# Gated cross-attention and routed feed-forward: single-row operands, a later copy of wo, and reordered VectorE steps

## The edit

- The vectors of ones and of the mask, and bv, were rows of 128-partition buffers padded with zeros; they become operands of one partition. The padding memsets and a wait before the load of bv go.
- The four one-column matmuls of v_col come before the transposes of wk, and the single warm-up matmul behind them becomes three. The other one moves from before the transposes of wk to behind them.
- In step 1 VectorE builds VB after smax(1, 1) and no longer before it.
- The transposes of wo come after query(2), their copy on ScalarE after the query's copies. The narrow products with wo and the first two routing logits go to bank A and no longer to bank T1; transpose_P(1, 1) waits for the copy of wo and no longer for the logits, and transpose_O(0), which writes bank A, waits for them.
- In step NT-3 the router's steps are no longer finished before norm.

```diff
--- before.py
+++ after.py
@@ -161,9 +161,9 @@
         wr4 = {n: stage("W1", 512).rearrange("p (k d) -> p k d", k=2) for n in ("wk", "wq", "wv", "wo")}
         for n in ("wk", "wv"):
             wT[n] = stage("W1", 512).rearrange("p (k d) -> p k d", k=2)
-        rows = PT1[:, 0:3, :].rearrange("p c n -> p (c n)")
-        row, first = rows[0:1, :], PT1[:, 3, :]
-        bvr = PT[0][:, 0:2, :].rearrange("p c n -> p (c n)")
+        bvr = stage("W1", D, 1)
+        one_row = stage("W1", 128, 1)
+        row = PT1[0:1, 0:3, :].rearrange("p c n -> p (c n)")
         scr = stage("W1", 320)
         selv = stage("W2", NC * 128, LK)
         bmask = stage("W2", NC * 51)
@@ -461,8 +461,7 @@
             for lo, v in ((0, bq), (2, bk)):
                 e.dma_start(brow[lo:lo + 2, :].rearrange("m (r x) -> m r x", r=4),
                             v.rearrange("(r m x) -> m r x", r=4, m=2)).then_inc(d["bqk"], 16)
-            e.wait_ge(g["dve_ones"], 4)
-            e.dma_start(bvr[0:1, :], bv.rearrange("(o d) -> o d", o=1)).then_inc(d["bv"], 16)
+            e.dma_start(bvr, bv.rearrange("(o d) -> o d", o=1)).then_inc(d["bv"], 16)
             e.memset(powers[:, 0:1], -0.5).then_inc(g["pool_own"], 1)
             own.up()
             e.memset(powers[:, 1:2], -1.0).then_inc(g["pool_own"], 1)
@@ -677,11 +676,6 @@
                         copy_XX(n + 1)
                     copy_PT(n - 1, 2)
                     exp(n, 1)
-                if n == 1:
-                    e.wait_ge(g["pe_wT"], 4)
-                    e.wait_ge(g["act_tg"], 1)
-                    e.activation(wT["wo"][:, :, 0:D], bank["T1"].rearrange("p (k d) -> p k d", k=2), ACT.Copy,
-                                 scale=tg[:, 0:1]).then_inc(g["act_wT"], 1)
                 if n + 1 < NT:
                     query(n + 1)
                 if n >= 3:
@@ -693,11 +687,15 @@
                 if n >= 3:
                     gate_exp(n - 3)
                 if n == 1:
+                    e.wait_ge(g["pe_wT"], 4)
+                    e.wait_ge(g["act_tg"], 1)
+                    e.activation(wT["wo"][:, :, 0:D], bank["T1"].rearrange("p (k d) -> p k d", k=2), ACT.Copy,
+                                 scale=tg[:, 0:1]).then_inc(g["act_wT"], 1)
                     e.wait_ge(g["pe_wT"], 5)
                     e.wait_ge(g["pe_lg"], 2)
-                    e.activation(wT["wo"][:, :, D:DX], bank["T1"][:, 0:16].rearrange("p (k d) -> p k d", k=2),
-                                 ACT.Copy, scale=tg[:, 0:1]).then_inc(g["act_wT"], 1)
-                    e.activation(boR[:, :], bank["T1"][:, 16:24], ACT.Copy, scale=tg[:, 0:1]).then_inc(g["act_wT"], 1)
+                    e.activation(wT["wo"][:, :, D:DX], pA[:, 256:272].rearrange("p (k d) -> p k d", k=2), ACT.Copy,
+                                 scale=tg[:, 0:1]).then_inc(g["act_wT"], 1)
+                    e.activation(boR[:, :], pA[:, 272:280], ACT.Copy, scale=tg[:, 0:1]).then_inc(g["act_wT"], 1)
             r_of = {}
 
             def regs(s):
@@ -948,7 +946,7 @@
                 e.bn_aggr(mv2[:, j, 0:2], st[:, j, 0:6]).then_inc(g["dve_mv2"], 1)
 
             def x_logits(i):
-                a = bank["T1"][:, 24 + 8 * i:32 + 8 * i] if i < 2 else bank["T1"][:, 0:E]
+                a = pA[:, 280 + 8 * i:288 + 8 * i] if i < 2 else bank["T1"][:, 0:E]
                 e.wait_ge(g["pe_lg"], max(i + 1, 2))
                 e.wait_ge(g["pool_sd"], i + 1)
                 if i == 0:
@@ -1139,10 +1137,7 @@
                     g["dve_first"], 1)
 
             e.memset(onesb[:, :], 1.0).then_inc(g["dve_ones"], 1)
-            e.memset(PT1[:, 0:4, :], 0.0).then_inc(g["dve_ones"], 1)
-            e.wait_ge(g["dve_ones"], 2)
-            e.memset(first[0:1, :], 1.0).then_inc(g["dve_ones"], 1)
-            e.memset(bvr, 0.0).then_inc(g["dve_ones"], 1)
+            e.memset(one_row, 1.0).then_inc(g["dve_ones"], 1)
             e.memset(vm[:, 18:19], 1.0 / D).then_inc(g["dve_ones"], 1)
             e.memset(taken[:, E:9], 0.0).then_inc(g["dve_ones"], 1)
             e.memset(capped[:, 0:1], 0.0).then_inc(g["dve_ones"], 1)
@@ -1213,9 +1208,9 @@
                 next(gated_row, None)
                 if n >= 2:
                     resid(n - 2)
+                t = smax(n, 1)
                 if n == 1:
                     value_blocks()
-                t = smax(n, 1)
                 next(row_stats, None)
                 ssub(n, 1, t)
                 if n == 0:
@@ -1239,8 +1234,6 @@
                 if n + 2 < NT:
                     normed1(n + 2)
                 next(routed, None)
-                if n == NT - 3:
-                    together(routed)
                 next(normal, None)
                 next(routed, None)
                 next(normal, None)
@@ -1599,6 +1592,8 @@
                     e.wait_ge(g["act_P"], 2 * i + 2)
                     if i == 0:
                         e.wait_ge(g["dve_VB"], 1)
+                    elif i == 1:
+                        e.wait_ge(g["act_wT"], 4)
                     else:
                         e.wait_ge(g["dve_xg"], i + 1)
                         if i == NT - 3:
@@ -1632,6 +1627,8 @@
             def transpose_O(i):
                 e.wait_ge(g["dve_On"], i + 1)
                 e.wait_ge(g["act_Q"], 2 * min(i + 2, NT - 1) + 1)
+                if i == 0:
+                    e.wait_ge(g["dve_xg"], 2)
                 if i == NT - 1:
                     e.wait_ge(g["act_OT"], NT - 1)
                 transpose(pA[:, 0:128], On[:, 0:128])
@@ -1646,7 +1643,7 @@
                 t.then_inc(g["pe_pr"], 1)
 
             def x_logit_out(i):
-                return bank["T1"][:, 24 + 8 * i:32 + 8 * i] if i < 2 else bank["T1"][:, 0:E]
+                return pA[:, 280 + 8 * i:288 + 8 * i] if i < 2 else bank["T1"][:, 0:E]
 
             def route(i):
                 if i >= 2:
@@ -1686,21 +1683,21 @@
                 for k in range(2):
                     t = transpose(pA[:, 160 * k + LK * b:160 * k + LK * b + LK], ctxs[0:LK, b, 128 * k:128 * k + 128])
             t.then_inc(g["pe_ctxT"], 1)
-            e.wait_ge(g["dve_ones"], 3)
+            e.wait_ge(g["dve_ones"], 2)
             e.wait_ge(g["dve_row"], 2)
-            e.matmul(v_all, first, rows[:, 0:B * LK], start=True, stop=True).then_inc(g["pe_all"], 1)
+            e.matmul(v_all, one_row, valid_row, start=True, stop=True).then_inc(g["pe_all"], 1)
             e.wait_ge(g["dve_row"], 8)
-            e.matmul(pS[:, 1, 0:9 + B * LK], first, rows[:, B * LK:2 * B * LK + 9], start=True, stop=True).then_inc(
+            e.matmul(pS[:, 1, 0:9 + B * LK], one_row, row[:, B * LK:2 * B * LK + 9], start=True, stop=True).then_inc(
                 g["pe_all"], 1)
+            for b in range(B):
+                e.matmul(v_col[:, b:b + 1], valid_row[:, LK * b:LK * b + LK], one_row[:, 0:1], start=True,
+                         stop=True).then_inc(g["pe_vcol"], 1)
+            weight("wk", "T0")
             warm(1, pS[:, 3, :])
-            weight("wk", "T0")
             weight("wq", "T1")
             e.wait_ge(d["bqk"], 32)
             transpose(pS[:, 2, 0:4], brow).then_inc(g["pe_bq"], 1)
-            for b in range(B):
-                e.matmul(v_col[:, b:b + 1], rows[:, LK * b:LK * b + LK], first[:, 0:1], start=True,
-                         stop=True).then_inc(g["pe_vcol"], 1)
-            warm(1, pS[:, 3, :])
+            warm(3, pS[:, 3, :])
             e.wait_ge(g["act_wT"], 1)
             e.wait_ge(g["dve_ck"], 4)
             for m in range(2):
@@ -1740,7 +1737,7 @@
                     e.wait_ge(d["bv"], 16)
                     e.wait_ge(g["act_wT"], 3)
                     for b in range(B):
-                        e.matmul(pB[0:LK, 256 * b:256 * b + 256], first[:, 0:LK], bvr, start=(b == 0), stop=True,
+                        e.matmul(pB[0:LK, 256 * b:256 * b + 256], one_row[:, 0:LK], bvr, start=(b == 0), stop=True,
                                  skip_group_check=True)
                     for b in range(B):
                         for k in range(2):
@@ -1759,9 +1756,6 @@
                         transpose_x(n + 1)
                     transpose_P(n - 1, 2)
                     attend(n - 1, range(8 if n > 1 else NC))
-                if n == 1:
-                    e.wait_ge(g["act_PT"], 2)
-                    weight("wo", "T1")
                 if n + 1 < NT:
                     if n >= 1:
                         e.wait_ge(g["act_PT"], 3 * n)
@@ -1778,13 +1772,15 @@
                                      start=(k == 0), stop=(k == 1))
                     t.then_inc(g["pe_ln"], 1)
                 if n == 1:
-                    e.wait_ge(g["act_wT"], 4)
+                    e.wait_ge(g["act_PT"], 2)
+                    weight("wo", "T1")
+                    e.wait_ge(g["act_Q"], 5)
                     for k in range(2):
                         for m in range(2):
-                            e.matmul(bank["T1"][:, 8 * k:8 * k + 8], wr4["wo"][:, m, 128 * k:128 * k + 128],
```

(3 more changed lines are left out.)

## What the kernel has to compute

```python
# x: (2, 1024, 256), ctx: (2, 77, 256), 16 heads of 16
xn = layernorm(x)
Q = xn @ wq.T + bq;  K = ctx @ wk.T + bk;  V = ctx @ wv.T + bv
probs = softmax(where(causal | mask, -inf, Q K^T / 4))       # 77 keys
x = x + tanh(g_xattn) * ((probs @ V) @ wo.T + bo)
xt = layernorm(x)
p = softmax(xt @ Wr + br);  idx = argmax(p);  gate = max(p)  # 8 experts
h = relu((layernorm(xt) * ln_g + ln_b) @ W1[idx] + b1[idx])   # 256 -> 1024, one expert a token
out = x + tanh(g_ffn) * gate * (h @ W2[idx] + b2[idx])
```

## The kernel as it stood

| what | value |
|---|---|
| median of 3 executions | 283.76 us (283.53 to 285.03) |
| profiled execution, its own time | 285.03 us |
| its span | 282.9 us |
| TensorE busy | 273.5 us (97%) |
| VectorE busy | 203.0 us (72%) |
| ScalarE busy | 166.5 us (59%) |
| TensorE's share of the chain that ended last | 85% |

### Profiler output for the unedited kernel

The page is one execution under the profiler, slowest core; times in us unless marked ns, Lnnn a source line. Parts: engine busy times, 40 slices in busy tenths (PEclk is TensorE's granted clock), DMA queues, the critical chain, the costliest instruction groups (busy, mean ns, idle before and its releaser), DMA issues.

```text
span 282.9 us, 7380 instructions
## 1 busy us (share of the span) xinstructions
PE 273.5 (97%) x2376; PEld 242.5 (86%) x2376; DVE 203.0 (72%) x686; ACT 166.5 (59%) x444; POOL 135.2 (48%) x259
## 2 busy tenths in 40 slices
PE   8999999999999999999999899999999999999993
PEld 4879899999899999997798789999878789988992
DVE  6589579888888888878869956795455627533554
ACT  2435467777677777666594645785437535443551
POOL 3344045777877778545776422443211342222322
PEclk9999799999999999999999979999999999999999
DMA  7999996010103454644333130412201111310112
GB/s 210 266 316 372 373 380 219 36 41 38 39 11 115 178 201 170 196 147 158 111 114 115 32 123 21 113 67 63 66 29 59 52 30 56 96 59 21 61 42 75
DMA packets 19693, 34.43 MB, mean 122 GB/s; under 512 B 2392, under 2 KB 14486, under 8 KB 19643
## 3 DMA queue, kind: packets, MB, share of 16 engines
q1 hardware_dynamic: 15369, 21.26, 23.3%
q0 software_dynamic: 4128, 12.49, 13.6%
q10 hardware_dynamic: 146, 0.07, 0.1%
HBM read 27.45 MB, written 6.75 MB: 121 GB/s over the span
## 4 chain that ended last, share of the span: by engine, by line
PE 85%; DVE 4%; DMA 4%; POOL 2%; issue 2%; ACT 0%; DVEq 0%; POOLq 0%; ACTq 0%
PE pS L1853 21%; PE pB L1923 11%; PE pB L1627 10%; PE pT L1540 7%; PE pB L1645 6%; PE pB L1928 5%; PE pA L1540 4%; PE pS L1583 4%; PE pA L1563 3%; PE pT L1563 2%; PE pT L1655 2%; DMA rows_dram<-pay 2%; DMA zin<-rows_dram,idxg 1%; DMA W2s<-in_ctx_dram 1%; PE pT L1898 1%
## 5 line engine op out<-in xcount | busy, mean ns | idle before, releaser
L1853 PE MATMUL pS<-znf,W1c 128*128 128x128 f32 x576 | 72.8, 281 | 0.4 <-issue 0.4
L1853 PEld LDWEIGHTS pS<-znf,W1c 128*128 128x128 f32 x576 | 68.6, 195 | 3.7 <-issue 3.0
L457 POOL DMA_INDIRECT out_dram<-yo,idxs x17 | 17.3, 1020 | 76.8 <-DVE yo L1334 65.7
L744 ACT ACTIVATE hA<-pS,b1s 128x128 f32<-128x128 f32 x72 | 20.5, 368 | 35.1 <-PE pS L1853 33.9
L1627 PE MATMUL pB<-VB,PT 128*128 128x51 f32 (+1 forms) x320 | 39.0, 270 | 0.2 <-DVE xs L939 0.2
L1923 PE MATMUL pB<-W2p,hT 128*128 128x512 f32 x136 | 38.9, 407 | 0.2 <-DVE ticks L1343 0.2
L1627 PEld LDWEIGHTS pB<-VB,PT 128*128 128x128 f32 (+1 forms) x320 | 38.1, 192 | 0.6 <-issue 0.6
L1303 DVE TENSOR_SCALAR hA<-pS,b1s 128x128 f32<-128x128 f32 x72 | 20.3, 345 | 19.2 <-PE pS L1853 15.8
L604 ACT ACTIVATE Pb<-Pb 128x616 f32<-128x616 f32 x32 | 23.0, 718 | 15.2 <-DVE Pb L913 15.2
L755 ACT ACTIVATE hT<-hA 128x512 fp32r<-128x512 f32 x36 | 23.0, 641 | 13.0 <-DVE hA L1303 12.9
L440 POOL DMA_INDIRECT zin<-rows_dram,idxg x21 | 22.4, 1068 | 11.4 <-issue 5.3
(11 more groups left out here) (278 smaller groups left out, 533.5 us busy)
## 6 DMA issues: line engine op xcount, KB each, us to landing
W1s<-in_L_ffn_W_dram SPq DMA_DIRECT2D x8, 1024.0 KB, 10.1
W2s<-in_L_ffn_W_dram SPq DMA_DIRECT2D x8, 1024.0 KB, 11.5
rows_dram<-pay POOLq DMA_DIRECT2D x16, 260.0 KB, 2.5
xs<-in_x_dram SPq DMA_DIRECT2D x3, 512.0 KB, 6.4
W2s<-in_sel_dram SPq DMA_DIRECT2D x1, 385.0 KB
zin<-rows_dram,idxg POOLq DMA_INDIRECT x21, 3.7
out_dram<-yo,idxs POOLq DMA_INDIRECT x17
W1s<-in_L_xattn_wk_dram SPq DMA_DIRECT2D x1, 256.0 KB, 3.2
```

What stands on the lines that cost most here:

```text
L1853: t = e.matmul(pS[:, 2 * (s % 2) + n, 128 * c:128 * c + 128], W1c[k][n][:, 128 * c:128 * c + 128], znf[s % 2][:, 128 * k:128 * k + 128], s ...
```

## Forecast, written ahead of the run

TensorE, almost never idle from 4 us on, was taken to bound both places changed. Additions of 0.4 + 0.6 + 0.3 + 0.5 = 1.8 us, less some overlap, plus a chance of a delayed rate rise, gave 285.4 us, range 284.0 to 286.8.

## Measured

Change in run time: +0.62%.

The kernel after took 284.09 us (median of 20 executions, 281.54 to 286.68), the kernel before, in 20 executions of the same comparison, 281.81 us (280.33 to 291.05). The ratio is 1.0062 with a 95% interval of 1.0034 to 1.0091: slower by 1.75 us (0.0062 of 281.81). The profiled execution of after took 284.67 us; its span is 282.9 us, as long as that of before. The medians and spans hide what happened, because both contain stretches in which TensorE runs at half its clock, and these fall differently from one execution to the next.

What follows compares the result with a forecast made beforehand.

Steps and rivals of the forecast that it cites:

- Direction: Whole kernel: slower by over 0.5% given 0.60, within 0.5% 0.33, faster by over 0.5% 0.07.
- The three waits: Attention loop: transpose_P(0,1) waits for VB 0.6 us, transpose_O(0) for routing logits 0.3, ranks(0) for the one-hot 0.5.
- The level: Whole kernel: 285.4 us, range 284.0 to 286.8, from 1.8 us of additions less some overlap.
- the other side: Clock dip avoided and rate rising one K projection earlier: about 2 us back, 283.4 us or less; no separate chance given.
- The prologue: Before the K projection: two more warm-up matmuls cost 0.87 us, the later start gives 0.47 back, 0.4 net.
- the memsets, the removed wait and the narrower operands: Prologue: almost nothing off TensorE, as one-row matmuls keep their columns; VectorE's memsets end long before 3.88 us.

Runs made afterwards that it cites:

- the loop's part of the change alone: Kernel before with VB late, wo and its products later in bank A, no early router finish, prologue as before: 284.14 us against 283.15, ratio 1.0036.
- the one-hot rows late alone: Kernel before, changed only so that the router's steps are not finished early in step 13: 283.19 us against 283.14, ratio 1.0020.
- the prologue's part alone: Kernel before, its loop kept, with one-row operands, v_col before wk, one and three warm-up matmuls: 283.37 us against 283.15, ratio 1.0002.
- the VB wait alone: Kernel before, changed only so that VectorE builds VB after smax(1,1): 283.50 us against 283.14, ratio 1.0008.

## Afterwards

### Why the prediction was right in direction and wrong in level and in parts

**The main cause.** The change adds three waits of TensorE in the attention loop, which put it 1.8 us behind, on an engine that has no slack there. In the profile of the changed kernel the transposes of the probabilities wait 0.74 us for VB, which VectorE now builds behind a reduction of 0.8 us; the first output transpose waits 0.44 us for the routing logits that share its bank; the ranks wait 0.45 us for the one-hot rows and start 0.6 us later. Side by side with the kernel before they are steps of 0.7, 0.5 and 0.6 us. With the loop's part of the change alone all three were there, and the kernel was slower: the ratio was 1.0036 (1.0003 to 1.0069), and the span times the mean granted clock rose by 2.32 us (1.77 to 2.83), against 1.82 us (1.33 to 2.29) for the whole change. With the one-hot rows late alone the step was 0.6 us in the trace, but the timed executions did not resolve it: by span times clock 0.30 us (-0.27 to 0.90) against the kernel before in the same comparison. That the waits are there and what they cost TensorE is shown. That they are the whole of the measured loss is not: the prologue's part alone, without any of them, came out 1.18 us (0.19 to 2.07) higher by span times clock.

**Direction.** The forecast was slower, as measured (ratio 1.0062, 1.0034 to 1.0091), by the reasoning that only what makes TensorE wait counts. That held.

**The three waits.** They were forecast at 0.6, 0.3 and 0.5 us, read from the rows of before, and came out at 0.7, 0.5 and 0.6. Each was 0.1 to 0.2 us too small: the releasing instruction was priced by its own end, without the time until the waiting engine starts (0.14 us behind the logits, 0.10 us behind the one-hot rows).

**The level: wrong.** The forecast was 285.4 us, and 284.09 us lies at the lower edge of its range. The step that failed is that 283.76 us, the median of three executions, was taken as the time of the kernel before; 285.4 us was that plus 1.6. The median over twenty was 281.81 us. Two of the first three executions, at 283.76 and 285.03 us, lay above 15 of the twenty. The profiled execution even showed why, two stretches of half clock, a late rise of TensorE's rate and two waits for issue, and this was read as a chance for the other side and not as a flaw of the starting number. Against 281.81 us the forecast of 285.4 is a rise of 1.3%, twice the measured 0.62%. Chance had a part on both sides: in three later comparisons the medians of the kernel before were 283.15, 283.14 and 282.69 us, so 281.81 was low in its turn, and the changed kernel, run again, was at a ratio of only 1.0017 (0.9981 to 1.0053). That the forecast rise of 1.6 us lies next to 1.75 us is partly luck as well, since the waits were priced 0.4 us too low and the clock was left out of the sum.

**The prologue: wrong as a constant.** It was priced at 0.87 us for two warm-up matmuls less 0.47 us, since the rate of TensorE was taken to rise at a fixed time near 10.4 us. It rises at another time from profile to profile. In the profiled execution of after it had not risen when the second half of the K projection began (0.98 us for its four matmuls, 0.69 in before), and the first scores were 1.32 us late, not 0.4. With the prologue's part alone the rate had risen before 5 us; the K projection then began at 8.13 us, as in the run with the old prologue and the changed loop, and the two added matmuls cost nothing. By the ratio the prologue alone cost 0.02% (-0.33% to +0.38%). What it costs on average, between 0 and the 1.2 us that its span times clock suggests, stays open. So does whether it moves the odds of an early rise: four of five profiles with padded operands had one, and one of five with one-row operands.

**The term that was missing: what the clock gives back.** The forecast's sum has no term for it; it stood only as the way to the other side. The mean granted clock of the changed kernel was 0.9937 over 37 executions and 0.9910 over 72 of the kernel before; 0.0027 (0.0010 to 0.0042) of 282 us is an estimated 0.8 us (0.3 to 1.2). The estimate is rough, since the recorded clock misses the half rate at the start and counts half clock behind TensorE's last matmul, which costs nothing (2.6 us of it in one profile of the changed kernel). The plain times of these executions differ by 0.87 us (0.40 to 1.33), where the waits alone are 1.8 us. With the loop's part alone the clock was 0.9952, and 0.9961 for the change with padded operands. A part of the mechanism was seen: where a stretch of half clock lay on the place of the VB wait, VectorE kept its speed and the wait vanished. But the version with the changed loop, one-row operands and the old order of the warm-up matmuls had 0.9891, and the versions with the VB wait alone and the last wait alone had 0.9912 and 0.9915, no more than before. That the waits cause the higher clock is not shown.

The Trainium skill, "TensorE: Matmul & The Clock Gate", section "Part 1: The HAM clock gate", says that the gate's window runs freely, so that the same kernel makes its transition at another point from run to run. The runs agree: the K projection was at the full rate in some profiles and at the half rate in others, the same kernel after among them (0.98 us in one and 0.69 us in the other for its second four matmuls).

**What held besides.** The forecast gave nothing for the memsets, the removed wait and the narrower operands, and no trace shows that they brought anything. The two matmuls of the mask's row took 0.83 us with 128 rows and 0.84 us with one, and their weight loads 0.50 us both times. The Trainium skill, same page, section "LDWEIGHTS (loading the stationary operand)", says that the time of a weight load goes by columns and not by the rows contracted, and the trace agrees: before, then after,

```profile
4.56 0.50 PEld L1691 LDWEIGHTS pB<-PT 128*128 128x128 f32 x2
```

```profile
4.72 0.50 PEld L1688 LDWEIGHTS pB<-PT,W1s 1*128 1x128 f32 x2 [0.25 <-issue]
```

### To carry to other kernels

On an engine that is busy 97% of the time, look at what it needs just in time. Half of VB was ready 0.15 us before TensorE used it, so what VectorE puts ahead of VB is on the path: a reduction of 0.8 us became a wait of 0.74 us. Add the hand-over of 0.1 us to such a price. Before adding up tenths of a microsecond, ask what the starting number contains; a median of three was 2 us above the median of twenty here, and medians of twenty to thirty-five of one kernel still went from 281.81 to 283.15 us. Span times granted clock spreads less, but it misses the half rate at the start. A single pair of profiles can agree to the last digit (282.9 us twice) while TensorE ran 3.15 us behind through half of it.

### What the hardware showed that was not expected

- TensorE's granted clock fell to 0.50, of its levels the 1.2 GHz one, while the engine was without a gap. In before it was busy for all of 23.0 to 29.6 us, the last 2.3 us of it with matmuls of 8 columns, and stood at 0.50 from 31 to 34 us. Four matmuls of the output projection took 2.12 us there, 1.16 us in the next tile. Two profiles had no such stretch, the one of the loop's part alone and the one of the change with padded operands: both had the three waits, and both an early rise.
- At the start the records show a granted clock of 1.00 while the matmuls run at the half rate: three 512-column bf16 matmuls took 1.46 us at 9 us in the kernel after, and 0.82 us with the prologue's part alone, whose rate had risen.
- In nine of ten profiles TensorE stopped for 1.0 to 1.1 us in two waits for issue among the 64 matmuls of 6 columns at 162 us. These matmuls are only some 14 ns apart where they run without a stop (64 in 0.87 us). The Trainium skill, "Runtime: NRT & Kernel Launch", section "Instruction fetch mechanics", says that the sequencer streams its program in blocks by its own DMA queue and that this is mostly hidden; that these waits are such a fetch would fit, but no run here tested it. In all ten profiles an instruction transfer of 16 KB lies within 1 us of the start of these matmuls, also in the one without the waits, so the transfer alone does not make them.
